# Attention features placed in quadrants of 32 rows by TensorE instead of stacked by DMAs

### What does this kernel compute?

```python
q, k, v = split(x @ Wq), split(x @ Wk), split(x @ Wv)          # 16 heads of 8 channels
scores_dot = einsum('bihd,bjhd->bhij', q, k) * scale
q_amp, k_amp = amp_norm(q), amp_norm(k)     # softplus(t) / sqrt(mean over the head of softplus(t)^2 + eps)
q_phi, k_phi = pi * tanh(split(x @ Wqp)), pi * tanh(split(x @ Wkp))
scores_phase = (einsum(q_amp*cos(q_phi), k_amp*cos(k_phi)) + einsum(q_amp*sin(q_phi), k_amp*sin(k_phi))) * scale
lam = 0.5 * tanh(lambda_raw)                                    # one per head
scores = where(causal, scores_dot + lam * scores_phase, -inf)
out = einsum(softmax(scores), v) @ Wo
```

### What does the change do?

TensorE places the features itself. Weights with zero columns and selection matrices spread the 8 channels of each of a group's four heads to the 32 rows of its quadrant (8 linear, 8 cosine, 8 sine, 8 empty), for queries and keys. ScalarE and VectorE then split each placed tile into high and low. A score is now the sum in PSUM of three matmuls of 32 rows (high*high, low*high, high*low), and in the second pass a fourth, minus ones against the split row maxima. All products of one head are issued in a row, then those of the next head. The first pass has 24 units of two heads, the second 12 pieces of four heads (one exponential each, over up to four banks), the first pass 8 units ahead. All restacking DMAs, their scratch, the fills of the stacks and 57 of the filler matmuls go; 12 filler matmuls are put in elsewhere. The order of the feature computation also changes: tangent hyperbolic, sine and cosine first, then the amplitude.

```diff
-    SCORE_PIECES, MAX_PIECES = 10, 11
-    LEAD = 18
+    QUERY_TILES = ((0, 1), (2,), (3,))
+    NCHUNK = len(QUERY_TILES)
+    MAX_UNITS = NCHUNK * PAIRS
+    KEY_TILES = (((0, 0),), ((1, 0), (3, 3 * P)), ((2, 0),))
+    LEAD = MAX_UNITS + 2
...
+            def place_linear(s, g):
+                mm(placed_in[s][:, g, :], w[:, W_LINEAR + (s * GROUPS + g) * P:W_LINEAR + (s * GROUPS + g + 1) * P], xT[:],
+                   start=True, stop=False)
+            def place_circle(s, n):
+                pe.wait_ge(circle_ready, 2 * s + n + 1)
+                for g in range(GROUPS):
+                    part = slice(32 * g, 32 * g + 32)
+                    last = mm(placed_in[s][:, g, :], consts[part, SPREAD + n * P:SPREAD + (n + 1) * P], circle[part, s, n, :],
+                              start=False, stop=(n == SIN))
...
+            def score_for_maxima(m):
...
+                for n, _ in heads:
+                    if chunk == 0:
+                        diagonal = out[:, n, :].rearrange("p (a b) -> p a b", a=2)[:, :, 0:P]
+                        mm(diagonal, ident_b[:], mask[:].unsqueeze(1).broadcast_to([P, 2, P]), start=True, stop=True)
+                    else:
+                        t = tiles[0]
+                        mm(out[:, n, t * P:(t + 1) * P], ident_b[:], mask[:], start=True, stop=True)
+                for n, part in heads:
+                    for a, b in ((high, high), (low, high), (high, low)):
+                        for t in tiles:
+                            at = 0 if chunk else HT * t - t * P
+                            last = mm(out[:, n, at:at + (t + 1) * P], a[Q][part, g, t * P:(t + 1) * P],
+                                      b[K][part, g, 0:(t + 1) * P], start=False, stop=True,
+                                      skip_group_check=True)
+                last.then_inc(scored, 1)
...
             def scores(n):
...
-                def tile(at, h, j):
-                    width = T - j * P
-                    return mm(ps_h[n % 3][:, at:at + width], keys[:, g * GH + h, j * P:(j + 1) * P],
-                              queries[:, g * GH + h, j * P:T],
-                              start=True, stop=True)
...
+                    pe.wait_ge(exp_done, n)
+                for h in range(GH):
+                    part = slice(32 * h, 32 * h + 32)
+                    for number, (keys, queries) in enumerate(((high[K], high[Q]), (high[K], low[Q]), (low[K], high[Q]), (None, None))):
+                        if keys is None and chunk == 0 and h == 0:
+                            pe.wait_ge(max_rows_ready, g + 1)
+                        for j, at in KEY_TILES[chunk]:
+                            weights = minus_ones[part, :] if keys is None else keys[part, g, j * P:(j + 1) * P]
+                            moving = max_rows[part, g % 2, j * P:T] if keys is None else queries[part, g, j * P:T]
+                            last = mm(ps_b[:, h, at:at + T - j * P], weights, moving, start=(number == 0 and at == 0),
+                                      stop=True, skip_group_check=True)
                 last.then_inc(h_done, 1)
...
+            find_maxima(0, MAX_UNITS)
+            turn_maxima(0)
+            find_maxima(MAX_UNITS, LEAD)
             for n in range(NSCORE):
                 scores(n)
+                g, chunk = divmod(n, NCHUNK)
+                if chunk == NCHUNK - 1 and g < GROUPS - 1:
+                    turn_maxima(g + 1)
+                find_maxima(LEAD + 2 * n, LEAD + 2 * n + 2)
...
+            for s in range(2):
+                for g in range(GROUPS):
+                    act.wait_ge(placed, s * GROUPS + g + 1)
+                    fn(high[s][:, g, :], placed_in[s][:, g, :], ACT.Copy).then_inc(high_ready, 1)
```

More of the change, by code:

```diff
@@ L63, in constants @@
         sel[:, 64 + (3 + j) * P:64 + (4 + j) * P] = takes
-    sel[:, 64 + 7 * P:64 + 8 * P] = np.where(rows[None, :] > rows[:, None], LOWEST / 300, 0.0)
-    head_of_feature = feature_heads()
-    sel[:, 64 + 8 * P:] = (head_of_feature[:, None] == head_of_feature[None, :]) / HD
+    quadrant, row = rows // (P // GROUPS), rows % (P // GROUPS)
+    spread = [(head_of_channel[:, None] % GH == quadrant[None, :]) * (rows[:, None] % HD + HD * n == row[None, :])
+              for n in (1, 2)]
+    mean_head = (head_of_channel[:, None] == head_of_channel[None, :]) / HD
+    minus = np.broadcast_to(-1.0 * (row < 2)[:, None], (P, P))
+    mask = np.where(rows[None, :] > rows[:, None], LOWEST / 300, 0.0)
     return {
@@ L801, in keep_busy, with fill @@
         nc.tensor.matmul(out[:], quiet[:, 0:P], quiet[:], start=True, stop=True)
-class AttentionStacks:
-    EARLY = 3
+class AttentionValues:
     def __init__(self, nc, ctx):
         self.nc = nc
-        self.queries, self.keys = (ctx.enter_context(nc.sbuf_tensor(f"attn_{side}", [P, H, T], F32R))
-                                   for side in ("queries", "keys"))
         self.v_ones = ctx.enter_context(nc.sbuf_tensor("attn_v_ones", [P, TC, H, 32], F32))
         self.filled = ctx.enter_context(nc.semaphore("attn_filled"))
[L817 to L825, removed]
+    def fill(self, pool):
         self.nc.gpsimd.memset(self.v_ones[:], 0.0).then_inc(self.filled, 1)
-        pool.wait_ge(self.filled, 2 * GROUPS + 1)
+        pool.wait_ge(self.filled, 1)
         each = self.v_ones[:].rearrange("p t (q h) c -> p (t q) h c", q=2)
@@ L831, in fill_values @@
         self.nc.gpsimd.memset(each[:, :, 4:8, 16 + HD:16 + HD + 1], 1.0).then_inc(self.filled, 1)
-        pool.wait_ge(self.filled, 2 * GROUPS + 2)
+        pool.wait_ge(self.filled, 2)
 def attention_phase(nc, rows, loads, stacks, norm, following):
     x, ident, quiet = rows.x, rows.ident, rows.quiet
-    GROUP_ROWS, ROWS = P // GROUPS, 12 * HD
-    SCORE_PIECES, MAX_PIECES = 10, 11
-    LEAD = 18
-    TURN_PIECE, SPLIT_PIECE = 1, 0
-    LAST_TURNED = -(-(GROUPS * MAX_PIECES - LEAD) * SCORE_PIECES // MAX_PIECES)
-    OUTPUT_TAKEN = 2 * SCORE_PIECES + 4
-    SCALE = HD ** -0.5
+    Q, K = 0, 1
+    COS, SIN = 0, 1
+    PAIRS = 2
+    SCALE = HD ** -0.5
+    QUERY_TILES = ((0, 1), (2,), (3,))
+    NCHUNK = len(QUERY_TILES)
+    MAX_UNITS = NCHUNK * PAIRS
+    NMAX = GROUPS * MAX_UNITS
+    KEY_TILES = (((0, 0),), ((1, 0), (3, 3 * P)), ((2, 0),))
+    NSCORE = GROUPS * NCHUNK
     PLACE = {0: (0, 4 * P), 1: (4 * P, 3 * P), 3: (7 * P, P), 2: (8 * P, 2 * P)}
     PT = 10 * P
[L853 to L865, removed]
+    TILE_ORDER = (0, 1, 3, 2)
+    MASKED_AFTER = (1, 2, 2, 3)
+    LEAD = MAX_UNITS + 2
+    BUFFERS = 4
+    TURN_AFTER = {0: MAX_UNITS} | {g: LEAD + 2 * NCHUNK * g - 2 for g in range(1, GROUPS)}
+    ring = []
+    for m in range(NMAX):
+        ring += [("turned", g) for g in range(GROUPS) if TURN_AFTER[g] == m]
+        ring.append(("maxima", m))
+    ring += [("turned", g) for g in range(GROUPS) if TURN_AFTER[g] == NMAX]
+    AT = {use: n for n, use in enumerate(ring)}
     with ExitStack() as ctx:
@@ L875, in sem @@
             return ctx.enter_context(nc.semaphore(f"attn_{name}"))
[L877 to L883, removed]
+        w, consts, col = loads.tiles
+        W_Q, W_K, W_QP, W_KP, W_V = (n * P for n in range(5))
+        W_O, W_LINEAR = 5 * P, 6 * P
+        MEAN, SPREAD, MINUS, MASK = 0, P, 3 * P, 4 * P
+        LAMBDA_RAW, LOW_ROW, LAMBDA, ONE, EPS, QUARTER, TANH_LAMBDA = (slice(n, n + 1) for n in range(7))
+        v_ones = stacks.v_ones
         xT = sb("xT", [P, T])
@@ L886, in attention_phase @@
         ident_b = sb("ident_b", [P, P], BF16)
+        minus_ones = sb("minus_ones", [P, P], F32R)
         v_rows = sb("v_rows", [P, T])
-        maxima = sb("maxima", [P, 2, GH, TC])
-        neg_max = [sb(f"neg_max{n}", [GH * TC, 2, P], F32R) for n in range(2)]
+        high = [sb(f"high{s}", [P, GROUPS, T], F32R) for s in range(2)]
+        low = [sb(f"low{s}", [P, GROUPS, T], F32R) for s in range(2)]
+        maxima = sb("maxima", [P, 2, TC, P])
+        by_row = maxima[:].rearrange("p g t (h r) -> p g t h r", r=P // GH)
@@ L925, in attention_phase @@
[L925 to L934, removed]
+        circle = flat[:, 0:4 * T].rearrange("p (s n t) -> p s n t", s=2, n=2)
@@ L935, in attention_phase @@
+        maxima_turned, max_high_ready, max_rows_ready = sem("maxima_turned"), sem("max_high_ready"), sem("max_rows_ready")
         h_done, exp_done, masked = sem("h_done"), sem("exp_done"), sem("masked")
         av_done, o_ready, inv_ready = sem("av_done"), sem("o_ready"), sem("inv_ready")
[L937 to L958, removed]
-            tile, blocks = ((queries, ((0, 2), (1,))), (keys, ((0, 1), (2,))))[s]
-            for block in blocks[low]:
-                row = 3 * HD + 2 * HD * block + HD * (n - 1)
-                engine.dma_start(tile[row:row + HD, FIRST].bitcast(F32),
-                             (value if low else high)[0:GROUP_ROWS, s, n, :]).then_inc(landed, 16)
@@ new lines, in attention_phase, with banks @@
```

(227 more changed lines are left out.)

424 lines of the change are left out of this document (96 added, 328 removed).

### Where does the old version spend its time?

The page is one execution under the profiler, slowest core; times in us unless marked ns, Lnnn a source line. Parts: engine busy times, 40 slices in busy tenths (PEclk is TensorE's granted clock), DMA queues, the critical chain, the costliest instruction groups (busy, mean ns, idle before and its releaser), DMA issues. The chain is left out here.

```text
span 261.2 us, 2780 instructions; the slowest of 8 cores (253.7 to 261.2 us)
## 1 busy us (share of the span) xinstructions
PE 197.2 (75%) x951; PEld 121.9 (47%) x951; DVE 136.1 (52%) x311; ACT 106.2 (41%) x182; POOL 85.4 (33%) x87
## 2 busy tenths in 40 slices
PE   7299996997879788779302810768599999898965
PEld 2146562564758565334102500537265445476844
DVE  4323889598483986369000900453447302664793
ACT  1124357113569901698000000043245874169831
POOL 2100469275246683955000000000202330245630
PEclk9859999799999979999955685575979999999999
DMA  5890000000007400013885462211000000000701
GB/s 123 272 318 26 4 0 0 0 0 3 1 3 171 153 3 0 0 43 115 137 179 172 90 69 72 100 72 55 29 3 3 4 3 0 4 0 36 289 0 40
DMA packets 6642, 16.90 MB, mean 65 GB/s; under 512 B 1572, under 2 KB 2788, under 8 KB 5892
## 3 DMA queue, kind: packets, MB, share of 16 engines
q1 hardware_dynamic: 6276, 16.32, 22.2%
q0 software_dynamic: 288, 0.39, 0.9%
q10 hardware_dynamic: 64, 0.02, 0.1%
HBM read 12.95 MB, written 2.92 MB: 61 GB/s over the span
## 5 line engine op out<-in xcount | busy, mean ns | idle before, releaser
L1361 POOL TENSOR_SCALAR_AFFINE_SELECT attn_probs<-attn_probs 128x512 f32<-128x512 f32 x16 | 10.0, 635 | 81.7 <-ACT attn_probs L1262 64.2
L1740 POOL TENSOR_TENSOR moe_hidden_low<-moe_hidden,moe_hidden_high 128x512 fp32r<-128x512 f32 x16 | 26.0, 1623 | 27.9 <-ACT moe_hidden L1707 27.8
L1407 DVE TENSOR_REDUCE attn_maxima<-attn_ps_p 128x1 f32<-128x384 f32 (+3 forms) x30 | 18.8, 640 | 30.7 <-PE attn_ps_p L1082 24.3
L658 POOL TENSOR_TENSOR rwkv_rs<-rwkv_recept,rwkv_state 128x256 f32<-128x256 f32 x15 | 11.2, 755 | 26.5 <-DVE rwkv_state L736 26.5
L1407 DVE TENSOR_REDUCE attn_maxima<-attn_ps_t 128x1 f32<-128x384 f32 (+3 forms) x14 | 9.0, 640 | 20.6 <-PE attn_ps_t L1082 14.9
L1706 ACT ACTIVATE moe_hidden_high<-moe_ps_h 128x1024 fp32r<-128x1024 f32 x16 | 16.4, 1022 | 6.1 <-PE moe_ps_h L1630 6.1
L1082 PE MATMUL attn_ps_p<-attn_keys,attn_queries 128*128 128x128 f32 (+3 forms) x44 | 18.7, 493 | 0.0
L1814 DVE TENSOR_TENSOR moe_hidden_low<-moe_hidden,moe_hidden_high 128x512 fp32r<-128x512 f32 x16 | 12.1, 753 | 11.2 <-ACT moe_hidden L1707 11.2
L1262 ACT ACTIVATE attn_probs<-attn_ps_q 128x512 f32<-128x512 f32 x11 | 6.6, 597 | 27.8 <-PE attn_ps_q L1128 27.8
L1128 PE MATMUL attn_ps_q<-attn_queries,attn_keys 128*128 128x512 f32 (+3 forms) x43 | 14.2, 396 | 2.8 <-DMA attn_queries<-attn_neg_max 2.7
L1707 ACT ACTIVATE moe_hidden<-moe_ps_h 128x1024 f32<-128x1024 f32 x16 | 16.3, 1018 | 0.0
(11 more groups left out here) (304 smaller groups left out, 475.4 us busy)
## 6 DMA issues: line engine op xcount, KB each, us to landing
moe_gate_all<-moe_gates SPq DMA_DIRECT2D x8, 512.0 KB, 7.2
experts_in_w<-in_w SPq DMA_DIRECT2D x2, 1024.0 KB, 11.6
attn_linear_kept<-attn_probs SPq DMA_DIRECT2D x4, 256.0 KB
mixing_in_w<-in_rwkv_weights SPq DMA_DIRECT2D x1, 816.0 KB, 6.4
attn_circle_kept<-attn_probs SPq DMA_DIRECT2D x4, 192.0 KB, 6.4
attn_circle_kept<-attn_probs SPq DMA_DIRECT2D x2, 384.0 KB, 8.2
attn_queries<-attn_circle_kept SPq DMA_DIRECT2D x3, 256.0 KB
attn_keys<-attn_circle_kept SPq DMA_DIRECT2D x3, 256.0 KB
```

What stands on the lines that cost most here:

```text
L1407: nc.vector.tensor_reduce(maxima[:, g % 2, h:h + heads, t], tiles, AX_X, ALU.max).then_inc(g_free, 1)
L1740: nc.gpsimd.tensor_tensor(hidden_low[:, h, T:], hidden[:, h, T:], hidden_high[:, h, T:].bitcast(F32), ALU.subtract).then_inc(low_ready[1], 1)
```

### How long did it take before?

| | us |
|---|---|
| median of 2 timed runs (264.29 to 266.11) | 265.2 |
| the profiled execution's own time | 262.91 |
| its span on the slowest core (cores 253.7 to 261.2) | 261.2 |
| TensorE busy over the span | 197.2 (75%) |
| VectorE, ScalarE, GpSimd busy | 136.1, 106.2, 85.4 |
| TensorE busy in 130 to 140 / 150 to 160 / 190 to 200 us of the span | 0.00 / 0.93 / 10.00 |

### Did it help?

The kernel now needs 2.9% more time.

The changed kernel takes 273.03 us (median of 11, 271.46 to 278.96) against 265.11 us (median of 10), a ratio of 1.0286 with a 95% interval of 1.0244 to 1.0329: slower by 2.9%. In some executions the cores of one die run at a lower clock and the time is some per cent longer; the ratios leave these out, so neither they nor the differences told from them need agree with the medians. The profiled execution took 272.68 us, its slowest core 270.9 us.

The account below looks back on a forecast made before the run. Attention was taken as bound first by restacking DMAs, then by TensorE. The last score was put at 125.5 + 84 + 13 - 4 = 218.5 us against 214.7, about 4 to 5 us slower: 270 us, between 255 and 286.

Parts of the forecast that it names:

- The restacking waits go, and scoring starts at 125.5 us: Start of attention: both TensorE waits, about 29 us, go; first score at 125.5 us instead of 141.8, despite more placing and splitting.
- 152,000 columns at full clock, 63 us of streaming, 84 with what each matmul costs: Two score passes: 496 matmuls at 2.4 columns per ns, plus 0.02 to 0.07 us each, need 73 to 97 us.
- a cold start at half clock: Score passes: TensorE starts at half clock, one of the items in about 13 us of additions, not sized alone.
- 13 us for all side costs: Score passes: two groups of value products, turns of maxima, cold start and row switches add about 13 us.
- Heads run one behind the other, and only their edges overlap, 4 us back: Score passes: one head's products share 32 rows and run serially; two overlap only where heads change, an estimated 4 us back.
- the sum of 93 us for both passes: First to last score: 84 us of matmuls plus 13 of additions minus 4 of overlap.
- Switches between 128 and 32 rows: Score passes: switches between 128 and 32 rows cost time, a part of about 13 us, not sized alone.
- The tail stays as it is: After the last score: the tail and the experts behind it keep their time, leaving the kernel about 4 to 5 us slower.
- The way to the other side: Score passes: more quadrant overlap or cheaper matmuls shrink them to some 65 us, time near 250; faster by over 2% had 0.2.

### Why the prediction came out right, and which of its steps were wrong

The forecast was 270 us (255 to 286), with slower by over 2% as its likeliest outcome (0.48); measured were 273.0 us against 265.1. The main cause of the loss is the matmul work of the two score passes: they stream three times the columns of before (152,000 against 49,000), and do so at half clock. TensorE was granted 0.50 of full speed from 130 to 210 us, with matmuls of 32 rows. From first to last score it was 95 us, where 73 us did before, DMA waits included, and this eats the 13.8 us that the earlier start wins. Two things beside the clock made the passes long: masks of 128 rows between products of 32 rows cost about 13 us, and issuing the products head by head about 14 us against product by product. Each is more than the whole loss of 8 us. With the same matmuls over 128 rows, which sums the scores of four heads and so is only a measure of time, the clock was 1.00 in nearly all of that stretch; the heads then no longer overlapped, and the kernel took 272.5 us.

- **The restacking waits go, and scoring starts at 125.5 us.** Right but for its size: it started at 128.05, 13.8 us earlier than before. Placing and splitting the features took 2.5 us more than put.
- **152,000 columns at full clock, 63 us of streaming, 84 with what each matmul costs.** The clock is the step that failed. The forecast had a cold start at half clock as a part of its 13 us for all side costs; measured was half clock for 80 us and more. At 1.2 GHz the same columns one by one are 127 us (152,000 / 1.2 per ns). The full-clock sum is what the kernel with 128-row products does: 93 us from first to last score, and 272.5 us in all.
- **Heads run one behind the other, and only their edges overlap, 4 us back.** Failed too, the other way. In the pieces of the second pass (four heads each) with four matmuls per head all four heads ran at once although the program has them in a row: where no other matmuls ran beside such a piece, 2,048 columns every 0.43 us at half clock, four per cycle. With eight per head only part overlapped, 8,192 columns in 5.7 us (1.2 per cycle). Issued product by product, those pieces took 3.2 us and the kernel 260.7 us. This overlap gave back what the clock took, so the sum of 93 us for both passes met 95 us by two errors that cancel: that the number was met is luck. The Trainium skill, "TensorE: Matmul & The Clock Gate", section "The mechanism" of its part on packing small matmuls, has weight loads for another row group pulled ahead of running matmuls, but matmuls start and end in program order. The traces agree with the overlap; by the recorded starts they do not agree with the order, as in a piece with eight matmuls per head the next head's first matmul began at 152.42 us and a matmul ahead of it in the program at 152.84.
- **Switches between 128 and 32 rows, a part of the 13 us for all side costs.** Under-sized. With the masks added by matmuls of the head's own 32 rows, which leaves out three quarters of the mask, and no other matmul changed, the kernel took 259.2 us: by the ratios about 13 us less at the same half clock, about 0.27 us for each of 48 switches, of which a part is overlap between pieces that the switches had cut. The Trainium skill, "TensorEngine Tiling (Array Packing)", section "Key Properties", says that changing the tiling mode drains TensorE; the unit that shrank from 1.59 to 1.22 us agrees.
- **The tail stays as it is.** Nearly: 46.5 us from the last score to the end before, 47.9 after. The eight filler matmuls that stood in it are gone too (65 went in all, not 57), and the value products of the third group have moved into it.
- **The way to the other side** was more overlap and some 250 us. The overlap came in part and the clock took it back. Product by product, with nothing left out, the kernel was faster than before the change (ratio 0.976, 0.972 to 0.980), so placing by TensorE need not lose. Without the switches it was faster too (ratio 0.981, 0.976 to 0.986), but with three quarters of the mask missing; what adding them costs was not measured.

What is shown of the clock is that it stayed at half with products of 32 rows, that with the same products over 128 rows it did not, and that neither the switches nor the order of the heads did it. The version over 128 rows had no overlap of heads either, and no version had 32-row products without any overlap, so the two are not wholly parted; more overlap changed nothing (0.50 both ways). Products of 32 rows did run at full clock where 128-row work stood around them, as the piece with eight matmuls per head (8,192 columns) shows:

| | clock 0.50 | clock 1.00 |
|---|---|---|
| head by head, 32 rows | 5.7 us | 3.2 us |
| product by product, 32 rows | 3.2 us | 1.3 us |
| head by head, 128 rows | not seen | 4.5 us |

What the half clock costs over the whole kernel was not isolated, since nothing tried raised it for 32-row products without adding work. With 72 idle matmuls of 128 rows added among the products the kernel took 283 us or more, and its cores differed: one with a mean clock of 0.929 ended 15.9 us ahead of one with 0.860. An estimate from these two: they were at half clock for about 38 and 79 us of their 265.4 and 281.3 ((1 - 0.929) / 0.5 and (1 - 0.860) / 0.5 of the span), so each microsecond at half clock cost about 0.4, and the 80 us of the changed kernel some 30. The two cheaper versions together were not tried.

### What carries over to other kernels?

Before splitting a 128-row matmul into several of 32 rows, count its columns at the half clock as well as at the full one, and read the granted clock of the stretch before anything else in the profile after. Try to keep what stands between the small tiles, such as masks, in the same row tiling, and issue products of different quadrants next to each other. A total that fits a forecast proves none of its terms: here a clock off by two and an overlap off by about as much cancelled.

### What did the runs show that had not been expected?

- TensorE busy for 10.00 of 10 us with 66 matmuls was still granted only 0.50, when nearly all of them had 32 rows; with 128 rows, 70 matmuls and 10.00 us busy it was granted 1.00.
- Matmuls of another quadrant overtook: by the recorded starts the ninth matmul of a piece began with the fifth.
- Four quadrants busy at once did not raise the clock: 0.50 in 140 to 150 us of the kernel that went product by product, TensorE busy 10.00 us.
- With 72 idle 128-row matmuls added among the products, the eight cores of one execution had their clock raised at different times, with spans from 265.4 to 281.3 us.
- In the changed kernel itself the clock rose behind 3.1 us of value products of 128 rows, and the last piece with eight matmuls per head then took 3.2 us instead of 5.7. Product by product and at full clock the same piece took 1.3 us.
